# Scaling branch 0's transposed blocks for branch 1, by gate rows repeated with DMA

## The chip, the cores and the metric

The kernel runs on 1 core of one Trainium2 chip. The metric is the device time of the program in microseconds (us). TensorE, VectorE, ScalarE and GpSimd compute; SP (SyncE) and ScalarE also issue the DMAs. On-chip memory (SBUF) has 128 partitions, called rows here.

## The reference

512 samples have 39 fields of 16 channels, looked up in tables of 1000 rows. A gate of 39 numbers a sample weighs the fields. For the plain and for the gated fields all 741 pairs give 16 numbers each; the 23,712 numbers go through a network 400-400-400-1 with batch normalization.

```python
xe = emb[x + OFFSETS[None, :]]                                # 512 x 39 x 16
z = jnp.max(xe, axis=2)
a = relu(relu(z @ sen_w1.T + sen_b1) @ sen_w2.T + sen_b2)     # 512 x 39
x_sen = a[:, :, None] * xe
x_con = concatenate([_bilinear_all(xe, Wb1), _bilinear_all(x_sen, Wb2)], axis=1)
# _bilinear_all(v, W): proj = einsum('bfe,de->bfd', v, W); proj[:, i] * v[:, j] for all i < j
h = x_con
for w, b, g, be in three layers: h = relu(_bn(h @ w.T + b, g, be))
return h @ mw3.T + mb3
```

## The kernel before

The work has two branches: branch 0 on the plain fields, branch 1 on the gated ones. The fields are in five blocks of 8 (the last has 7), so a block has 8 x 16 = 128 rows (112). For each branch and block TensorE **turns** the block (four 128x128 transposes, so that field and channel are rows and the 512 samples columns; `emb_t`, two buffers used in turn) and **projects** it (a matmul with `wb_diag`; `proj_t`). ScalarE copies both out of the accumulation memory (PSUM) and stores them in a scratch tensor in HBM, `blocks`, the turned block twice in a row so that a load can start at any field ("rotation").

The first layer is a sequence of 26 steps a branch, 52 in all, numbered through (n, branch 1 from 26). A step has three or four **tiles** of 128 rows of pair products. VectorE makes `feat` (projection times a rotated block), ScalarE rounds it to `feat_hi`, VectorE takes the rest, `feat_lo`; the weights `w_raw` become `w_hi` (ScalarE) and `w_lo` (VectorE) in the same way. TensorE then does 12 products a tile (4 groups of 128 samples; hi x hi, hi x lo, lo x hi) into four accumulators (lines 1135 to 1137). All step buffers are double: SP loads a step's weights when the step two before has its `w_lo`, ScalarE starts `w_hi` when TensorE has finished the step two before.

Steps of kind "rot" with block J take their second operand from `blocks` (`operands`, line 408, tile `opB`), 1 to 4 slices of 256 KB; steps of kind "diag" take theirs by up to 11 loads (`diag`, tiles `opA`, `opC`), placed in parts some steps earlier. One step, `FROM_CHIP` (the first rotation of block 3 in branch 0), multiplies with `emb_t` directly.

Each engine runs its instructions in the order written. Small work is placed between steps by `beside(plan, after, ...)`; `walk` merges these plans with the steps, and each engine goes through its own list. With `GATE_AFTER = 16`: VectorE takes the maxima over channels after step 15; TensorE has gate stages 0 to 3 after steps 16 to 19 (transposes of the maxima, two matmuls with `sen_w`, transposes back to samples as rows), ScalarE copies of stages 0 to 2 after steps 17 to 19. Then VectorE multiplies block j's untransposed fields by the gate after step 20+j (line 832), and for each block of branch 1 TensorE turns it after step 21+j and projects it after step 22+j; ScalarE's copies and stores follow one step later each. SP's list has the loads of a step and, between steps, the diagonal loads: those of step 26 wait until block 0 of branch 1 has been turned, projected and stored.

Of the kernel before, what the change touches and what calls it, by code (L numbers as in the profile page):

```python
# [78 lines left out]
FROM_CHIP = STEPS.index(("rot", 3, 0))  # L79
# [55 lines left out]
def walk(work_beside):  # L135

    out, n = [], EARLY_STEPS
    while n < NB * NSTEP:
        count = 1
        while (n + count) % NSTEP and STEPS[(n + count) % NSTEP][:2] == STEPS[n % NSTEP][:2] \  # L140
                and n + count - 1 not in work_beside and FROM_CHIP not in (n, n + count):
            count += 1
# [30 lines left out]

def diag_count(n):

    return sum(16 * diag_dmas(m) for m in diag_steps() if EARLY_STEPS <= m <= n)


def operand_count(n):


    return sum(16 for m in range(EARLY_STEPS, n + 1)
               if m % 2 == n % 2 and STEPS[m % NSTEP][0] == "rot" and m != FROM_CHIP)


def build(nc, x_in, xt_in, emb_in, sen_w_in, sen_b_in, wb_in, w0_in, w12_in, w3_in, b3_in, affine_in, y_out):
# [15 lines left out]
    with ctx:  # L202
# [7 lines left out]
        field_base = sb("field_base", [P, BT, FIELDS], i32)  # L210
# [12 lines left out]
        zmax = sb("zmax", [P, BT * FIELDS])  # L223
        gate_all = sb("gate_all", [P, 3, BATCH])
        gate_t = gate_all[0:FIELDS, :, :]
        emb_t = sb("emb_t", [P, 2, BATCH])
        proj_t = sb("proj_t", [P, NB, BLOCKS, BATCH])
        opA = sb("opA", [P, TMAX, BATCH])
# [52 lines left out]
        emb_ps, gate_ps0, gate_ps1 = [bank[6], bank[4]], bank[6], bank[7]  # L281
# [58 lines left out]
        gated = sem("gated")  # L340
# [22 lines left out]
        def block_rows(J):  # L363

            if SLOTS * J < BLOCK_PICKED:
                return halves[:, 0:BT, SLOTS * J:SLOTS * (J + 1), :]
            c = P * J - CHANNELS * BLOCK_PICKED
            return rows_b[:, :, c:c + ROWS[J]].rearrange("p t (f e) -> p t f e", e=CHANNELS)
# [12 lines left out]
        def _(sp):  # L381
# [23 lines left out]
            def operands(br, J, k, s):  # L405

                per = PER_STEP[J]
                sp.dma_start(opB[:, s, 0:per, :], slices(br, J, k * (per * CHANNELS), P, per, CHANNELS)).then_inc(op_in[s], 16)
# [22 lines left out]
            def diag(n, part):  # L431
# [3 lines left out]
                if part == 0:  # L435
                    sp.wait_ge(feat_ready, last_diag(n) + 1)
                    sp.wait_ge(v_stored[J], 16 * (br + 1))
# [6 lines left out]
                else:  # L444
                    sp.wait_ge(v_stored[J - 1], 16 * (br + 1))
# [38 lines left out]
            weights(2, 2, 0, 0)  # L484
            sp.wait_ge(embt_ready, 2)
# [18 lines left out]
            beside_steps = {"diag": diag, "mlp": mlp}  # L504
            for what, *args in walk(BESIDE_SP):
# [7 lines left out]
                def body(i, s):  # L513
                    sp.wait_ge(w_lo_ready, n0 + i - 1)
                    weights(n0 + i, n0, s, i)
                    if kind == "rot" and n0 != FROM_CHIP:
                        sp.wait_ge(feat_ready, n0 + i - 1)
                        sp.wait_ge(v_stored[J], 16 * (br + 1))
                        operands(br, J, k0 + i, s)
# [43 lines left out]
        def _(act):  # L563
            def turn(br, J):
                m, R = br * BLOCKS + J, ROWS[J]
                act.wait_ge(embt_ps_ready, m + 1)
                if m >= 2:
                    o = m - 2
                    if o <= 3:
                        act.wait_ge(feat_ready, (1, 3, 4, FROM_CHIP + 1)[o])  # L570
                    act.wait_ge(v_stored[o % BLOCKS], 16 * (o // BLOCKS + 1))
                    act.wait_ge(proj_ps_ready, o + 1)
                act.activation(emb_t[0:R, m % 2, :], emb_ps[m % 2][0:R, :], ACT.Copy).then_inc(embt_ready, 1)
                if m == 0:
                    return
                if m == 1:
                    return
                act.wait_ge(embt_ready, m + 1)
                act.dma_start(scratch[br, J, 0:2 * R, :].rearrange("(u r) b -> r u b", u=2),
                              emb_t[0:R, m % 2:m % 2 + 1, :].to_broadcast([R, 2, BATCH])).then_inc(v_stored[J], 16)  # L580
# [745 lines left out]
```

## Time and profile before

| | us |
|---|---|
| median of 3 runs | 488.09 (487.64 to 488.88) |
| the profiled execution | 487.94 |
| its span, first to last instruction | 486.1 |
| TensorE busy | 478.6 (98%) |
| VectorE busy | 351.5 (72%) |
| ScalarE busy | 215.5 (44%) |
| granted TensorE clock | 1.0 of full speed |

The profile is of one execution. PE is TensorE, DVE VectorE, ACT ScalarE, POOL GpSimd; SPq and ACTq are the queues that issue DMAs. A matmul's duration overlaps with the next one's, so TensorE's pace is read from the starts. The accumulators' names are those of the memory they reuse (`looked`, `distance`, `tail`). A row of the timeline names start, duration, engine, line, operation, written tile <- read tiles and their shapes; in brackets stands idle time before it and who ended it. 81 MB are moved in the span, 167 GB/s on average.

### The profile page before, as it was taken

The numbers are of one execution on the slowest core, as the hardware profiler recorded it, in microseconds if no ns is written. First come the engines' busy times: TensorE is split into PE (matmuls) and PEld (weight loads), VectorE is DVE, ScalarE is ACT, GpSimd is POOL, SyncE is SP. The second block draws the span as 40 slices with busy tenths as digits, with TensorE's granted clock in tenths as the row PEclk, the third lists the DMA queues.
The fourth block names the chain that finished last, engine by engine and source line by source line (L and its number), as shares of the span: only waits on it lengthen the run. The fifth ranks groups of instructions, "written<-read, shape, count | busy, mean of one in ns | idle before, by whom it ended". The sixth has DMA issues, their size and how long they took to land.

```text
span 486.1 us, 6638 instructions
## 1 busy us (share of the span) xinstructions
PE 478.6 (98%) x2618; PEld 454.7 (94%) x2620; DVE 351.5 (72%) x358; ACT 215.5 (44%) x208; POOL 118.0 (24%) x102
## 2 busy tenths in 40 slices
PE   8999999999999999999999999999999999999997
PEld 5899999999999989999899999999999999999873
DVE  7788897758778865964858877768778785672665
ACT  5874544334444434343535335254434524341564
POOL 7777888878820000000000000000000000000230
DMA  8267878445674571419679976423864552310000
GB/s 221 74 206 235 298 212 284 121 149 179 198 217 160 183 237 46 160 74 317 218 295 335 224 237 187 146 80 137 270 186 159 185 171 89 114 66 1 1 1 0
DMA packets 35690, 81.07 MB, mean 167 GB/s; under 512 B 6050, under 2 KB 9644, under 8 KB 35565
## 3 DMA queue, kind: packets, MB, share of 16 engines
q1 hardware_dynamic: 29361, 73.28, 47.2%
q10 hardware_dynamic: 3616, 6.75, 3.9%
q0 software_dynamic: 2688, 0.69, 1.4%
q8 instruction: 17, 0.28, 0.2%
q14 instruction: 8, 0.07, 0.0%
HBM read 70.41 MB, written 6.62 MB: 158 GB/s over the span
## 4 chain that ended last, share of the span: by engine, by line
PE 83%; DVE 9%; ACT 4%; DMA 2%; issue 1%; SPq 0%; ACTq 0%; DVEq 0%
PE looked L1135 12%; PE looked L1136 12%; PE looked L1137 12%; PE distance L1137 12%; PE distance L1135 12%; PE distance L1136 12%; PE looked L1103 2%; PE looked L1228 2%; DMA opB<-blocks 2%; DVE feat_lo L972 1%; PE distance L1228 1%; DVE feat L894 1%; DVE feat_lo L869 1%; DVE feat L852 1%; DVE halves L813 1%
## 5 line engine op out<-in xcount | busy, mean ns | idle before, releaser
L701 ACT ACTIVATE w_hi<-w_raw 128x1600 fp32r<-128x1600 f32 (+2 forms) x48 | 67.0, 1395 | 161.7 <-PE distance L1137 149.8
L967 DVE TENSOR_TENSOR w_lo<-w_raw,w_hi 128x1600 fp32r<-128x1600 f32 (+4 forms) x61 | 79.7, 1324 | 80.5 <-ACT w_hi L701 80.5
L1135 PE MATMUL looked<-w_hi,feat_hi 128*128 128x400 f32 (+1 forms) x364 | 127.2, 350 | 1.9 <-DVE feat_lo L972 1.5
L1136 PE MATMUL looked<-w_lo,feat_hi 128*128 128x400 f32 (+1 forms) x364 | 125.4, 344 | 0.0
L1137 PE MATMUL looked<-w_hi,feat_lo 128*128 128x400 f32 (+1 forms) x364 | 125.2, 344 | 0.0
L1137 PE MATMUL distance<-w_hi,feat_lo 128*128 128x400 f32 (+1 forms) x364 | 125.0, 343 | 0.0
L1135 PE MATMUL distance<-w_hi,feat_hi 128*128 128x400 f32 (+1 forms) x364 | 125.0, 343 | 0.0
L1136 PE MATMUL distance<-w_lo,feat_hi 128*128 128x400 f32 (+1 forms) x364 | 124.5, 342 | 0.0
L550 POOL DMA_INDIRECT rows_b<-in_emb,table_row x84 | 108.2, 1288 | 25.6 <-issue 25.3
L972 DVE TENSOR_TENSOR feat_lo<-feat,feat_hi 128x2048 fp32r<-128x2048 f32 (+4 forms) x61 | 99.7, 1652 | 1.4 <-ACT feat_hi L703 1.4
L558 POOL TENSOR_TENSOR feat_lo<-feat,feat_hi 100x512 fp32r<-100x512 f32 x6 | 7.8, 1293 | 327.6 <-ACT feat L734 327.6
L703 ACT ACTIVATE feat_hi<-feat 128x2048 fp32r<-128x2048 f32 (+2 forms) x48 | 82.4, 1717 | 7.7 <-DVE feat L852 7.6
L852 DVE TENSOR_TENSOR feat<-proj_t,opB 128x2048 f32<-128x2048 f32 (+3 forms) x48 | 79.5, 1673 | 8.0 <-DMA opB<-blocks 8.0
L1135 PEld LDWEIGHTS looked<-w_hi,feat_hi 128*128 128x128 f32 (+1 forms) x364 | 68.3, 188 | 6.5 <-issue 6.3
L1136 PEld LDWEIGHTS looked<-w_lo,feat_hi 128*128 128x128 f32 (+1 forms) x364 | 68.4, 188 | 0.5 <-issue 0.5
L1137 PEld LDWEIGHTS looked<-w_hi,feat_lo 128*128 128x128 f32 (+1 forms) x364 | 68.4, 188 | 0.0
L1136 PEld LDWEIGHTS distance<-w_lo,feat_hi 128*128 128x128 f32 (+1 forms) x364 | 68.3, 188 | 0.0
L1135 PEld LDWEIGHTS distance<-w_hi,feat_hi 128*128 128x128 f32 (+1 forms) x364 | 68.3, 188 | 0.0
L1137 PEld LDWEIGHTS distance<-w_hi,feat_lo 128*128 128x128 f32 (+1 forms) x364 | 68.2, 187 | 0.0
L852 DVE TENSOR_TENSOR feat<-opA,opC 128x1024 f32<-128x1024 f32 (+4 forms) x11 | 18.0, 1655 | 1.3 <-DMA opC<-blocks 1.3
L1103 PEld LDWEIGHTS looked<-proj_t,opC 125*128 125x128 f32 x128 | 16.8, 192 | 0.9 <-issue 0.3
L1103 PE MATMUL looked<-proj_t,opC 125*128 125x128 f32 x128 | 16.9, 274 | 0.1
(151 smaller groups left out, 298.1 us busy)
## 6 DMA issues: line engine op xcount, KB each, us to landing
w_raw<-in_w SPq DMA_DIRECT2D x30, 800.0 KB
w_raw<-in_w SPq DMA_DIRECT2D x20, 600.0 KB
opB<-blocks SPq DMA_DIRECT2D x29, 256.0 KB, 4.5
opC<-blocks SPq DMA_DIRECT2D x7, 768.0 KB, 5.9
opB<-blocks SPq DMA_DIRECT2D x7, 512.0 KB, 7.2
blocks<-emb_t ACTq DMA_DIRECT2D x6, 512.0 KB, 3.7
opB<-blocks SPq DMA_DIRECT2D x2, 1024.0 KB, 9.1
blocks<-proj_t ACTq DMA_DIRECT2D x7, 256.0 KB, 3.9
```

The costliest lines, as they stand in the source:

```text
L550: pool.indirect_dma_start(rows_b[:, t, CHANNELS * (f - BLOCK_PICKED):CHANNELS * (f - BLOCK_PICKED + 1)], None, emb_in, bass.IndirectOffset ...
L558: pool.tensor_tensor(feat_lo[0:CH, layer, c, :], feat[0:CH, layer, c, :], feat_hi[0:CH, layer, c, :].bitcast(fp32), ALU.subtract).then_inc ...
L701: act.activation(w_hi[0:R, s, 0:T, :], w_raw[0:R, s, 0:T, :], ACT.Copy).then_inc(w_hi_ready, 1)
L703: act.activation(feat_hi[0:R, s, 0:T, :], feat[0:R, s, 0:T, :], ACT.Copy).then_inc(feat_hi_ready, 1)
L852: last = dve.tensor_tensor(dst, first, second, ALU.mult)
L967: last = dve.tensor_tensor(w_lo[0:R, s, a:b, :], w_raw[0:R, s, a:b, :], w_hi[0:R, s, a:b, :].bitcast(fp32), ALU.subtract)
L972: last = dve.tensor_tensor(feat_lo[0:R, s, a:b, :], feat[0:R, s, a:b, :], feat_hi[0:R, s, a:b, :].bitcast(fp32), ALU.subtract)
L1103: last = pe.matmul(out, onehot[:, f % LOOKUPS, b * P:(b + 1) * P], table[:, f, :].rearrange("p (t e) -> p t e", t=TT), start=True, stop=True)
L1135: pe.matmul(out, hi, w_hi[0:R, s, q, :], start=start, stop=False)
L1136: pe.matmul(out, hi, w_lo[0:R, s, q, :], start=False, stop=False)
L1137: last = pe.matmul(out, lo, w_hi[0:R, s, q, :], start=False, stop=False)
L1228: return pe.matmul(dst[c][0:CH, :], weights[0:CH, layer, k, c * CH:(c + 1) * CH], inputs[0:CH, layer, k, :], start=start, stop=stop)
```

## The change

Branch 1's blocks are no longer multiplied before the turn and turned again. Branch 0's turned blocks are multiplied by the gate in the turned form, where a field's gate value must stand in all 16 of its rows: SP repeats each row of the gate (39 rows of 512, in `gate_t[:, 2, :]`) 16 times by five DMAs inside SBUF, one a block, into memory that the untransposed fields have left (`gate_rows`). The turned blocks 0 to 2 come from a new tile `kept` (block 0 copied from `emb_t` in the early steps, 1 and 2 loaded from `blocks` beside steps 11 and 12); 3 and 4 are still in `emb_t` and are scaled in place. The gate starts one step earlier (`GATE_AFTER = 15`), its fourth stage is gone. VectorE scales block J after step 20+J, TensorE projects it after step 21+J, ScalarE stores the scaled block after its step 21+J and the projection after 22+J. In branch 1 the first rotation of block 3 comes wholly from the chip, and of the first rotations of blocks 1 and 2 the first slice. `field_base` shares memory with `zmax`, and the gate's first PSUM bank is another.

```diff
-GATE_AFTER = 16
+GATE_AFTER = 15
 place_block(0, 3, 7)
 place_block(0, 4, 15)
-beside(BESIDE_DVE, GATE_AFTER - 1, "gate", 0)
-for stage in range(4):
+beside(BESIDE_DVE, GATE_AFTER, "peak")
+for J in (1, 2):
+    beside(BESIDE_SP, GATE_AFTER - 5 + J, "keep", J)
+beside(BESIDE_SP, GATE_AFTER + 4, "repeat")
+for stage in range(3):
     beside(BESIDE_PE, GATE_AFTER + stage, "gate", stage)
-    if stage < 3:
-        beside(BESIDE_ACT, GATE_AFTER + stage + 1, "gate", stage)
+    beside(BESIDE_ACT, GATE_AFTER + stage + 1, "gate", stage)
 for J in range(BLOCKS):
-    beside(BESIDE_DVE, GATE_AFTER + 4 + J, "gate", 3, J)
-    place_block(1, J, GATE_AFTER + 5 + J)
+    beside(BESIDE_DVE, GATE_AFTER + 5 + J, "scale", J)
+    beside(BESIDE_PE, GATE_AFTER + 6 + J, "project", 1, J)
+    beside(BESIDE_ACT, GATE_AFTER + 6 + J, "store", J)
+    beside(BESIDE_ACT, GATE_AFTER + 7 + J, "project", 1, J)
...
+        gate_rows = [tile[:, BATCH * c:BATCH * (c + 1)] for tile, c in (
+            (flat(rows_b), 0), (flat(rows_b), 1), (halves.rearrange("p x f e -> p (x f e)"), 0),
+            (halves.rearrange("p x f e -> p (x f e)"), 1), (flat(gate_all), 0))]
+        scaled_rows = [kept[:, J, :] for J in range(3)] + [emb_t[:, J % 2, :] for J in (3, 4)]
...
             weights(2, 2, 0, 0)
+            sp.dma_start(kept[:, 0, :], emb_t[:, 0, :]).then_inc(v_stored[0], 16)
             sp.wait_ge(embt_ready, 2)
...
+            def keep_block(J):
+                sp.wait_ge(v_stored[J], rows_stored(0, J))
+                first = P if J == 1 else 0
+                sp.dma_start(kept[:, J, :], scratch[0, J, first:first + P, :]).then_inc(fetched[J], 16)
+
+            def repeat_gate():
+                sp.wait_ge(z_ready, 2)
+                sp.wait_ge(embt_ps_ready, BLOCKS)
+                sp.wait_ge(gate_ready, 3)
+                for J in range(BLOCKS):
+                    sp.dma_start(gate_rows[J][0:ROWS[J], :], gate_t[SLOTS * J:SLOTS * J + WIDTH[J], 2, :].unsqueeze(1).to_broadcast(
+                        [WIDTH[J], CHANNELS, BATCH])).then_inc(fetched[J], 16)
...
+            def store_scaled(J):
+                act.wait_ge(embt_ready, BLOCKS + J + 1)
+                store(1, J, scaled_rows[J][0:ROWS[J], :].unsqueeze(1))
...
-                if stage == 3:
-                    dve.wait_ge(gate_ps_ready, 4)
...
-                    dve.tensor_tensor(rows, rows, a, ALU.mult).then_inc(gated, 1)
...
+            def scale(J):
+                rows = scaled_rows[J][0:ROWS[J], :]
+                dve.wait_ge(fetched[J], 32 if J in (1, 2) else 16)
+                dve.wait_ge(embt_ready, BLOCKS + J)
...
+                dve.tensor_tensor(rows, rows, gate_rows[J][0:ROWS[J], :], ALU.mult).then_inc(embt_ready, 1)
...
+                own = scaled_rows[J] if br else emb_t[:, J % 2, :]
+                if here and J < 3:
+                    dve.tensor_tensor(feat[:, s, 0:J, :], proj_t[:, br, 0:J, :],
+                                      own.unsqueeze(1).to_broadcast([P, J, BATCH]), ALU.mult)
+                    parts = [(J, T)]
...
-                    for t in range(BT):
-                        last = pe.transpose(gate_ps1[:, t * FIELDS:(t + 1) * FIELDS],
-                                            gate_t[:, 2, t * P:(t + 1) * P], ident[0:FIELDS, 0:FIELDS])
```

## Rows read from the trace of the kernel before

**Rows 1.** Page: busy time by engine; share of the chain by engine.

```profile
PE 478.6 (98%) x2618; PEld 454.7 (94%) x2620; DVE 351.5 (72%) x358; ACT 215.5 (44%) x208; POOL 118.0 (24%) x102
...
PE 83%; DVE 9%; ACT 4%; DMA 2%; issue 1%; SPq 0%; ACTq 0%; DVEq 0%
```

**Rows 2.** TensorE's timeline: first products of steps 16 to 20 and 22 to 27.

```profile
154.37 0.43 PE L1135 MATMUL looked<-w_hi,feat_hi 128*128 128x400 f32 x1
...
162.20 0.43 PE L1135 MATMUL looked<-w_hi,feat_hi 128*128 128x400 f32 x1
...
172.08 0.45 PE L1135 MATMUL looked<-w_hi,feat_hi 128*128 128x400 f32 x1
...
181.99 0.45 PE L1135 MATMUL looked<-w_hi,feat_hi 128*128 128x400 f32 x1
...
191.29 0.45 PE L1135 MATMUL looked<-w_hi,feat_hi 128*128 128x400 f32 x1
...
209.21 0.43 PE L1135 MATMUL looked<-w_hi,feat_hi 112*128 112x400 f32 x1
...
217.07 0.43 PE L1135 MATMUL looked<-w_hi,feat_hi 128*128 128x400 f32 x1
...
227.10 0.43 PE L1135 MATMUL looked<-w_hi,feat_hi 128*128 128x400 f32 x1
...
238.21 0.42 PE L1135 MATMUL looked<-w_hi,feat_hi 128*128 128x400 f32 x1 [0.84 <-DVE feat_lo L972]
...
248.22 0.43 PE L1135 MATMUL looked<-w_hi,feat_hi 128*128 128x400 f32 x1
...
256.06 0.42 PE L1135 MATMUL looked<-w_hi,feat_hi 128*128 128x400 f32 x1 [0.20 <-DVE feat_lo L972]
```

**Rows 3.** Timeline: a projection alone; ScalarE's copies and w_hi.

```profile
107.47 1.02 PE L1066 MATMUL looked<-emb_t,wb_diag 128*128 128x512 f32 x2
...
108.51 0.34 PE L1136 MATMUL looked<-w_lo,feat_hi 128*128 128x400 f32 x1
...
109.78 1.21 ACT L701 ACTIVATE w_hi<-w_raw 128x1200 fp32r<-128x1200 f32 x1 [0.65 <-ACT proj_t L585]
...
172.18 0.68 ACT L596 ACTIVATE gate_all<-tail,sen_b 39x512 f32<-39x512 f32 x1 [5.31 <-PE tail L1079]
...
250.24 1.54 ACT L701 ACTIVATE w_hi<-w_raw 128x1600 fp32r<-128x1600 f32 x1 [0.48 <-ACT emb_t L573]
...
265.13 1.54 ACT L701 ACTIVATE w_hi<-w_raw 128x1600 fp32r<-128x1600 f32 x1 [4.52 <-PE distance L1137]
...
273.86 1.54 ACT L701 ACTIVATE w_hi<-w_raw 128x1600 fp32r<-128x1600 f32 x1 [5.38 <-PE distance L1137]
```

**Rows 4.** SP's issues, time to landing of line 408's at 176.63, VectorE's feature product.

```profile
176.18 0.35 SPq L397 DMA_DIRECT2D w_raw<-in_w  x1
...
176.63 0.39 SPq L408 DMA_DIRECT2D opB<-blocks  x1
...
DMA to landing us min/median/max: 5.4/5.4/5.4
...
219.65 0.38 SPq L413 DMA_DIRECT2D opC<-blocks  x1
...
231.48 2.29 DVE L852 TENSOR_TENSOR feat<-proj_t,opB 128x2048 f32<-128x2048 f32 x1 [6.14 <-DMA opB<-blocks]
```

**Rows 5.** Stretches (us, five engines' busy, clock, DMA share, GB/s); small copies' landing.

```profile
220.00:230.00 10.00, 10.00 (x56) 9.47 (x55) 4.63 (x3) 3.68 (x4) 0.00 (x0) 1.00 1.03 321
...
245.00:250.00 5.00, 5.00 (x28) 4.46 (x28) 1.85 (x1) 1.19 (x2) 0.00 (x0) 1.00 1.03 409
...
274.00:282.00 8.00, 8.00 (x46) 8.00 (x45) 6.30 (x3) 3.20 (x2) 0.00 (x0) 1.00 1.04 204
...
opB<-emb_t SPq DMA_DIRECT2D x1, 32.0 KB, 2.8
...
opB<-emb_t SPq DMA_DIRECT2D x1, 64.0 KB, 2.2
```

More of the change, by code:

```diff
@@ L78 @@
 EARLY_STEPS = len(EARLY)
-FROM_CHIP = STEPS.index(("rot", 3, 0))
+WHOLLY_FROM_CHIP = [br * NSTEP + STEPS.index(("rot", 3, 0)) for br in range(2)]
+FROM_CHIP = WHOLLY_FROM_CHIP + [NSTEP + STEPS.index(("rot", J, 0)) for J in (1, 2)]
 BESIDE_PE, BESIDE_ACT, BESIDE_DVE, BESIDE_SP = {}, {}, {}, {}
@@ L140, in walk @@
         while (n + count) % NSTEP and STEPS[(n + count) % NSTEP][:2] == STEPS[n % NSTEP][:2] \
-                and n + count - 1 not in work_beside and FROM_CHIP not in (n, n + count):
+                and n + count - 1 not in work_beside and not {n, n + count} & set(FROM_CHIP):
             count += 1
@@ L339, in build @@
         gate_ready = sem("gate_ready")
-        gated = sem("gated")
+        fetched = [sem(f"fetched{j}") for j in range(BLOCKS)]
         h0_copied = sem("h0_copied")
@@ L687, in mlp @@
                 act.activation(mlp_hi[0:CH, layer, :, :], mlp_raw[0:CH, layer, :, :], ACT.Copy).then_inc(mlp_hi_ready, 1)
-            beside_steps = {"turn": turn, "project": project, "gate": gate, "mlp": mlp}
+            beside_steps = {"turn": turn, "project": project, "gate": gate, "mlp": mlp, "store": store_scaled}
             for what, *args in walk(BESIDE_ACT):
@@ L834, in product, with peak @@
-            def product(br, kind, J, s, T, R, from_chip, parts):
+            def peak():
+                dve.wait_ge(packed, 1)
+                for j in range(2, BLOCKS):
+                    dve.wait_ge(gathered[j], 16 * BT * GATHERED[j])
+                most = zmax[:, :].rearrange("p (t f) -> p t f", t=BT)
+                dve.tensor_reduce(most[:, :, 0:BLOCK_PICKED], halves[:, 0:BT, 0:BLOCK_PICKED, :],
+                                  AX.X, ALU.max).then_inc(z_ready, 1)
+                dve.tensor_reduce(most[:, :, BLOCK_PICKED:FIELDS], rows_b[:, :, :].rearrange("p t (f e) -> p t f e", e=CHANNELS),
+                                  AX.X, ALU.max).then_inc(z_ready, 1)
@@ L849, in product @@
                         first = proj_t[:, br, a:b, :]
-                        second = emb_t[:, J % 2, :].unsqueeze(1) if from_chip else opB[:, s, 0:1, :]
-                        second = second.to_broadcast([P, b - a, BATCH])
+                        second = (own.unsqueeze(1) if here else opB[:, s, 0:1, :]).to_broadcast([P, b - a, BATCH])
                     last = dve.tensor_tensor(dst, first, second, ALU.mult)
@@ L943, in _ @@
                 if what != "run":
-                    (gate if what == "gate" else mlp)(*args)
+                    {"peak": peak, "scale": scale, "mlp": mlp}[what](*args)
                     continue
@@ L949, in _ @@
                 T, R = TILES[m0], STEP_ROWS[m0]
-                parts = [(0, 2), (2, T)] if br == 0 and n0 <= GATE_AFTER else [(0, T)]
+                parts = [(0, 2), (2, T)] if br == 0 and n0 <= GATE_AFTER + 1 else [(0, T)]
                 if kind == "rot":
@@ L1047, in turn @@
                         pe.wait_ge(packed, 1)
-                if br == 0 and GATHERED[J]:
+                if GATHERED[J]:
                     pe.wait_ge(gathered[J], 16 * BT * GATHERED[J])
-                if br == 1:
-                    pe.wait_ge(gated, J + 1)
                 if m >= 2:
```

100 lines of the change are left out of this document (44 added, 56 removed).

## The prediction

> **What bounds the kernel now.** Read the page first: TensorE is busy 98% of the span and holds 83% of the chain that ended last [rows 1]. Between the early steps and the tail the kernel is a string of steps, each 48 products (36 where a step has three tiles) at a steady pace. The first product of each step [rows 2] gives the price of whatever else TensorE does. A plain step of four tiles takes 8.73 us (ScalarE's w_hi, which waits for TensorE's steps, starts at 265.13 and 273.86 [rows 3]), so 0.182 us a product and 6.55 us for three tiles. What a gap between first products has beyond that is a small operation of TensorE's or a wait. Two of the first products carry a wait for feat_lo, 0.84 and 0.20 us; elsewhere in the part that is changed TensorE is fed in time. So a change pays only where it takes TensorE's own small operations or these two waits away, and it costs wherever it makes step data late.
>
> **1. The gate's stretch.** From [rows 2]: step 16 to 17 takes 7.83 us, 1.28 over three tiles (a projection and the gate's first transposes); 17 to 18 takes 9.88 and 18 to 19 9.91, 1.15 and 1.18 over (a gate matmul each); 19 to 20 takes 9.30, 0.57 over (the four transposes back). The last 0.57 goes. The other three stay and move one step earlier, one gate matmul now right behind a projection: the two pipeline refills beside a gate matmul become one, which I put at 0.15. **Saves 0.7.**
>
> **2. Branch 1's turns.** Before, from the first product of step 20 to that of step 27 [rows 2]: steps 20 and 21 together 17.92 (0.46 over: one turn), then 7.86, 10.03, 11.11, 10.01, 7.84, which are 1.31, 1.30, 2.38, 1.28 and 1.29 over their 36 or 48 products. Sum 8.02. After, five projections stand alone. One alone is in the trace: it starts at 107.47, the second product of its step at 108.51 [rows 3]; less one product that is 0.86. Five are 4.30. The wait of 0.84 goes with its cause: SP stood at the diagonal loads of step 26 until branch 1's first projection was in HBM, so the first of them was issued at 219.65 and step 25's operand came at 231.48 [rows 4]. In the new order that projection runs before step 22 instead of after it, some 7 us earlier; the diagonal loads go out at about 214, step 25's operand lands near 225, and it is wanted near 229. What is late next is ScalarE: after a projection at X it starts w_hi at X+2.3 (109.78 against 107.47 [rows 3]), X+2.6 with a store issued between, and TensorE can start that step 5.82 later (250.24 to 256.06 [rows 2, 3]), at X+8.4. Where the step in between has three tiles TensorE gets there at about X+7.8. That is so for step 23 (loses 0.26, since the refill is then hidden) and step 27 (loses 0.5). **Saves 8.02 - 4.30 - 0.76 = 3.0.**
>
> **3. VectorE.** Five multiplications of a 128x512 block replace five of the same size; the split first rotations add two short instructions at steps 27 and 29. VectorE is busy 72% of the span [rows 1], so all this costs nothing; if that cover were gone it would be 0.3 us. The wait of VectorE for the transposes back goes too, and gives nothing, since step 21 shows no wait.
>
> **4. The early copy of block 0 and the loads of blocks 1 and 2.** One issue on SP in the early steps, where SP next stands waiting for block 1's turn, and two later ones. 256 KB each, beside loads with slack. Cost 0; up to 0.3 if the early copy delays the shifted rows, which VectorE already takes as they land.
>
> **5. The repeated gate rows.** This decides. SP now waits, after step 19's loads, for the third gate result; behind that wait in SP's queue stand step 20's weights and operand, the first diagonal loads of step 22 and step 21's loads. When it ends: before, ScalarE took the first gate matmul's result at 172.18 for 0.68 us [rows 3]; now that matmul lies a step earlier and the second is in its place, later by what the first adds there, 1.15 less 0.15, so the last gate result is there at 172.18 + 1.0 + 0.68 = 173.9. Step 20's weights now go out behind five repeats (four of 256 KB, one of 224: 1.28 MB), at about 176.3, and its operand at 176.8. When step 20's operand is wanted: its first product comes at 191.29 before, 0.7 earlier now, 190.6; step 25 shows 6.73 us from its feature product on VectorE to its first product on TensorE (231.48 to 238.21 [rows 2, 4]), so by 183.9. When it lands: a pair of 800 KB weights and a 256 KB operand, issued at 176.18 and 176.63, was in after 5.4 us, 5.85 from the first issue [rows 4]. Ahead of it now lie 1.28 MB, whose rate no row shows. Upper end of the rate: a stretch full of 128-row transfers, 321 GB/s [rows 5]: 4.0 us, the operand lands at 173.9 + 5.85 + 4.0 = 183.8, no loss. Lower end: the smallest copy from few SBUF rows, 32 KB from 16 rows in 2.8 us [rows 5], is 11.7 GB/s if all of it were transfer, or 5.9 for the 8 rows a repeat reads: an absurd 218 us, since 64 KB landed no slower, but a bound. The nearest row that isn't a 128-row transfer is the load of the second and third layers' weights, 1.25 MB into 100 rows, during which the engines show full busy and 204 GB/s [rows 5]. I take that rate: 1.28 MB in 6.3 us, landing at 186.1 (173.9 + 5.85 + 6.3), **a loss of 2.2**. Step 21's operand, behind 0.93 MB of diagonal loads and another pair, lands some 6 us later and is wanted 10 us later: nothing.
>
> On this the Trainium skill has a rule that speaks against the change. In the 100-row stretch the rate is 204/321 = 0.64 of the full one [rows 5]. DMA: Bandwidth & Descriptors, Rules for kernel authors, says that a transfer whose outermost dimension is under 16 stays on at most that many engines; by its section on the choice of engines 100 rows run on 10 of 16, 0.63, and the trace agrees. For the repeats, 8 outer rows, it gives half rate; that is the first rival.
>
> **Sum.** The profiled run took 487.94 (span 486.1 and 1.8 around it), 0.15 under the median of 488.09. 487.94 - 0.7 - 3.0 + 2.2 = 486.4. At full rate it would be 484.2.
>
> **Rival 1: the repeats run at half rate, no change.** Speaks for it: a repeat reads 8 rows, one per gated field, and the rate fell with the shape in the only row that tests it. Against: the copies inside SBUF in the trace are never slow. 1.28 MB at 160 GB/s is 8.0 us, landing at 187.8, loss 3.9: 487.94 - 3.7 + 3.9 = 488.1.
>
> **Rival 2: the source rows are the limit, slower.** Each repeat reads the same 8 rows 16 times over. If those rows sit behind two ports that each pass what one DMA engine passes, 409/16 = 25.6 GB/s in the fullest stretch [rows 5], a repeat takes 5.1 us and five 25.6, since each reads its own small group and they queue in order. Step 20's operand then lands at 173.9 + 5.85 + 25.6 = 205.4, 21.5 late; with the other engines' shares of the loads already in, about 20: 504. It decides from the point where the repeats hold under some 135 GB/s together, for then the loss passes the 3.7 saved by more than 0.3%. For it: nothing in the trace reads so much from so few rows. Against: nothing in the trace shows a port's limit either, as 32 and 64 KB from 16 and 32 rows landed in 2.8 and 2.2 us [rows 5], all of it latency as far as can be seen. In the Trainium skill, SBUF — State Buffer, Door 1: The DMA port swizzle, partitions 0 to 3 share one port and 4 to 7 the next, and 27.6 GB/s were measured on one; an estimate from that page is 4.7 us a repeat and a result near 502; no row of this trace tests it.
>
> **Rival 3: the wait at step 25 only moves.** If branch 1's first projection is not stored earlier, because ScalarE reaches it late, the wait at step 25 stays, 2.38 - 1.30 = 1.1 us of part 2: 486.4 + 1.1 = 487.5. Against: ScalarE is busy 44% of the span [rows 1], and the projection moves by a whole step.
>
> **Chances.** Forecast (rate between 204 and 321 GB/s) 0.40, rival 1 0.20, rival 2 0.33, rival 3 and the like 0.07. A measurement of this kernel tells 0.3%, 1.5 us, from no change. Faster (under 486.6) is the forecast's case, 0.40; same is rivals 1 and 3, and a few hundredths less for repeats between the two rates, 0.24; slower is rival 2 and that remainder, 0.36. Time 486.4. Its own range is 484.0 to 488.5; as a third of the chance lies with rival 2, the range that holds 8 in 10 reaches to it: 484.0 to 504.5.
>
> **What would show it.** The gap from step 19's to step 20's first product: 8.7 if part 5 costs nothing, 11 by the forecast, near 13 by rival 1, near 29 by rival 2, with VectorE's feature product of step 20 put down to the DMA of opB. The time from issue to landing of the five repeats: about 8 us or less for the last by the forecast, 25 by rival 2. Part 1: no 39-row transposes on TensorE. Part 2: gaps between first products of 8.0, 9.2, 9.6, 9.6 and 7.7 from step 22 on, and no wait at step 25. The prediction is wrong if TensorE waits somewhere else after step 27, or if step 20 waits for its weights and not for the operand.

## The result, and the profile after

The changed kernel takes 503.06 us (median of 4 runs, 502.10 to 503.43) against 488.00 (4 runs, 487.64 to 488.88): a ratio of 1.0307, 95% interval 1.0295 to 1.0319. It is 3.1% slower. The forecast was 486.4; rival 2, the one on the slow side, gave 504. The profiled execution took 503.43, 15.5 more than the 487.94 of before.

The page of the changed kernel: busy time by engine, granted TensorE clock and GB/s in 40 slices, shares of the chain.

```profile
PE 478.6 (95%) x2596; PEld 454.9 (91%) x2596; DVE 351.3 (70%) x360; ACT 212.6 (42%) x203; POOL 119.2 (24%) x102
...
PEclk9999999999999997599999999999999999999999
...
GB/s 236 67 224 252 251 285 227 96 181 169 267 178 184 48 72 204 169 193 238 214 256 253 248 202 194 171 111 131 207 218 144 220 155 124 86 88 1 1 0 1
...
PE 82%; DVE 8%; ACT 3%; SPq 3%; DMA 2%; issue 1%; ACTq 0%; DVEq 0%
```

TensorE shows the same busy time, 478.6 us as in [rows 1], in a span of 501.6 instead of 486.1. That it is the same is two changes that cancel: the run with one repeat a step (below), which has no such wait, shows 476.1, and the rest are products at a lower clock. There is one hole: slices 14 and 15 (from 163 to 188 us) move 48 and 72 GB/s, and right behind them the clock falls. SP's queue, 0% of the chain before [rows 1], has 3% of it.

The timeline of the changed kernel around step 20: SP's issues (L527 the repeats, L406 weights, L417 operand), VectorE's feature product, TensorE.

```profile
173.81 1.42 SPq L527 DMA_DIRECT2D rows_b<-gate_all  x2
175.28 8.78 SPq L527 DMA_DIRECT2D halves<-gate_all  x2
184.10 3.64 SPq L527 DMA_DIRECT2D gate_all<-gate_all  x1
187.79 2.00 SPq L406 DMA_DIRECT2D w_raw<-in_w  x1
189.90 3.23 SPq L417 DMA_DIRECT2D opB<-blocks  x1
...
199.24 1.54 ACT L731 ACTIVATE w_hi<-w_raw 128x1600 fp32r<-128x1600 f32 x1 [22.28 <-DMA w_raw<-in_w]
...
200.55 2.29 DVE L888 TENSOR_TENSOR feat<-proj_t,opB 128x2048 f32<-128x2048 f32 x1 [21.27 <-DMA opB<-blocks]
...
181.78 0.34 PE L1165 MATMUL looked<-w_hi,feat_hi 128*128 128x400 f32 x1
...
207.25 0.67 PE L1165 MATMUL looked<-w_hi,feat_hi 128*128 128x400 f32 x1 [16.59 <-DVE feat_lo L1008]
...
209.72 0.54 PE L1166 MATMUL distance<-w_lo,feat_hi 128*128 128x400 f32 x1
210.06 0.54 PE L1167 MATMUL distance<-w_hi,feat_lo 128*128 128x400 f32 x1
```

Read it from the top. The first two repeats are issued in 0.7 us each. The next two take SP 4.4 us each, the last 3.6, and even the weights behind them 2.0: the instruction that issues a DMA stands still itself. In the run without the repeats (below) the issues of step 20's weights and operand take 0.33 and 0.38 us, here 2.00 and 3.23, so what holds them up is the repeats in front of them. So step 20's operand is issued at 189.90 where the prediction had 176.8. It is in SBUF at 200.55 and was wanted at 183.9. TensorE then waits 16.59 us, and its first 16 products then start some 0.333 us apart (the last two rows), where the pace is 0.182.

The same stretch in windows: five engines' busy time, granted clock, DMA share, GB/s.

```profile
175.00:180.00 5.00, 5.00 (x30) 5.00 (x29) 4.10 (x2) 1.96 (x2) 0.00 (x0) 1.00 0.45 50
180.00:185.00 5.00, 5.00 (x29) 5.00 (x28) 0.00 (x0) 0.00 (x0) 0.00 (x0) 1.00 0.46 77
185.00:190.00 5.00, 5.00 (x30) 5.00 (x29) 0.00 (x0) 0.00 (x0) 0.00 (x0) 1.00 0.39 95
...
200.00:205.00 5.00, 0.00 (x0) 0.00 (x0) 4.21 (x3) 2.68 (x2) 0.00 (x0) 0.50 1.01 264
205.00:210.00 5.00, 2.75 (x8) 2.78 (x9) 3.43 (x3) 1.54 (x1) 0.00 (x0) 0.50 0.57 143
```

While the first repeats run, the DMA engines are busy 45% and move 50 GB/s. The share is a mean over 16 engines. It looks as if two things were wrong at once: about half of the engines take no part, and those that do move little. The window doesn't say which engines work; the runs below with more outer rows test it. The clock after TensorE's idle stretch is 0.50 of full speed, 1.2 GHz.

The account of 15.5: the wait moves step 20's first product from 190.50 (where step 19's products end) to 207.25, +16.75; 16 products at half clock, 16 x (0.333 - 0.182) = +2.4; the savings of parts 1 and 2, -3.6.

### The profile page after: what moved, and what is told of

The parts are those of the page before. It is cut to its first block, busy times and chain, and to the rows that moved or that the text cites. A ratio compares the mean times of both kernels' runs of the same rounds, so it can differ in the third digit from the quotient of the medians.

```text
span 501.6 us, 6557 instructions
## 1 busy us (share of the span) xinstructions
PE 478.6 (95%) x2596; PEld 454.9 (91%) x2596; DVE 351.3 (70%) x360; ACT 212.6 (42%) x203; POOL 119.2 (24%) x102
## 4 chain that ended last, share of the span: by engine, by line
PE 82%; DVE 8%; ACT 3%; SPq 3%; DMA 2%; issue 1%; ACTq 0%; DVEq 0%
PE looked L1165 12%; PE looked L1166 12%; PE looked L1167 12%; PE distance L1167 12%; PE distance L1165 12%; PE distance L1166 12%; SPq L527 3%; DMA opB<-blocks 2%; PE looked L1258 2%; PE looked L1133 2%; DVE feat_lo L1008 1%; PE looked L1100 1%; PE distance L1258 1%; DVE feat L930 1%; DVE feat_lo L905 1%
## 5 line engine op out<-in xcount | busy, mean ns | idle before, releaser
L1165 PE MATMUL looked<-w_hi,feat_hi 128*128 128x400 f32 (+1 forms) x364 | 129.1, 355 | 17.7 <-DVE feat_lo L1008 17.3
L576 POOL DMA_INDIRECT rows_b<-in_emb,table_row x84 | 109.4, 1303 | 25.6 <-issue 25.3
L888 DVE TENSOR_TENSOR feat<-proj_t,opB 128x2048 f32<-128x2048 f32 (+3 forms) x47 | 76.1, 1637 | 23.5 <-DMA opB<-blocks 23.5
L615 ACT ACTIVATE proj_t<-looked 128x512 f32<-128x512 f32 (+1 forms) x9 | 5.4, 597 | 31.4 <-PE looked L1100 31.4
```

The costliest lines, as they stand in the source:

```text
L576: pool.indirect_dma_start(rows_b[:, t, CHANNELS * (f - BLOCK_PICKED):CHANNELS * (f - BLOCK_PICKED + 1)], None, emb_in, bass.IndirectOffset ...
L888: last = dve.tensor_tensor(dst, first, second, ALU.mult)
L1165: pe.matmul(out, hi, w_hi[0:R, s, q, :], start=start, stop=False)
```

## The experiments

Thirteen runs. Their question: why do five repeats of 256 KB (the last 224; 1.28 MB together) hold the queue for so long? Theory A is few source partitions, theory B 8 outer rows and so half of the DMA engines, theory C the place of SP's wait for the gate. One measure serves all: from the issue of the first repeat to VectorE's feature product of step 20, less the 5.65 us that the loads of step 20 take alone. It is called the **price in the queue**. For the changed kernel it is 200.55 - 173.81 - 5.65 = 21.1 us.

**No repeats.** The five DMAs are left out, SP's wait for the gate is kept; scaling uses what stands in that memory, so the gate is missing from the output.

```diff
                 sp.wait_ge(gate_ready, 3)
-                for J in range(BLOCKS):
-                    sp.dma_start(gate_rows[J]..., gate_t[..., 2, :]...)
```

> The changed kernel without its five repeats; SP still waits for the last gate result and VectorE multiplies with whatever lies in the memory of the gate rows, so the gated branch's numbers are not computed. Theory A (the repeats themselves hold the DMA engines and the queue because each reads the same 8 rows of SBUF): the 3.7 us saved on TensorE are left, 484.2, and step 20 starts 8.7 after step 19. Theory C (SP's wait is the cost, step 20's loads are late in any case): still near 500.

Measured: 485.01 us (484.49 to 485.36; before in the same comparison 487.86), ratio 0.9941 (0.992 to 0.9961). The trace of this run, SP's issues of step 20 and VectorE:

```profile
175.03 0.33 SPq L406 DMA_DIRECT2D w_raw<-in_w  x1
175.45 0.38 SPq L417 DMA_DIRECT2D opB<-blocks  x1
...
180.68 2.29 DVE L887 TENSOR_TENSOR feat<-proj_t,opB 128x2048 f32<-128x2048 f32 x1 [0.24 <-DMA opB<-blocks]
```

The rest of the change brings 2.9 us, and the wait for the gate alone costs TensorE nothing at step 20 (180.68 - 175.03 = 5.65, the loads' own time). Theory C falls; the 18 us are the repeats'.

**Source rows apart.** The second gate matmul's weights and bias are laid out so that its result for field i of block J stands in partition 4i + J (block 4: 32 + 4i). A repeat still reads 8 rows, now in every fourth partition.

```diff
-    ... gate_t[SLOTS * J:SLOTS * J + WIDTH[J], 2, :].unsqueeze(1).to_broadcast([WIDTH[J], CHANNELS, BATCH])
+    ... gate_all[gate_row(SLOTS * J):gate_row(SLOTS * J + WIDTH[J] - 1) + 1:4, 2, :].unsqueeze(1).to_broadcast([WIDTH[J], CHANNELS, BATCH])
```

> The same five repeats with 8 source rows each, but the second gate matmul puts a block's fields four partitions apart (rows J, J+4, ..., J+28; block 4 in rows 32, 36, ...), so that the 8 rows lie in 8 groups of four partitions instead of two. Theory A (rows 0 to 3 share one port, 4 to 7 the next): a repeat no longer shares, the five take 6 to 8 us instead of 24, result 486 to 488. Theory B (8 outer rows put a transfer on 8 engines and that alone makes it slow): unchanged, 503.

Measured: 494.14 us, ratio 1.0128 (1.0106 to 1.0149). The trace of this run: first four of SP's repeats, and VectorE.

```profile
174.65 1.42 SPq L533 DMA_DIRECT2D rows_b<-gate_all  x2
176.12 1.84 SPq L533 DMA_DIRECT2D halves<-gate_all  x2
...
191.91 2.29 DVE L894 TENSOR_TENSOR feat<-proj_t,opB 128x2048 f32<-128x2048 f32 x1 [11.79 <-DMA opB<-blocks]
```

Its window of the repeats (five engines' busy time, clock, DMA share, GB/s):

```profile
175.00:180.00 5.00, 5.00 (x29) 5.00 (x28) 3.97 (x2) 2.80 (x2) 0.00 (x0) 1.00 0.44 125
```

The price is 11.6 us: of the repeats nothing but the partitions of the source changed, and 9.5 us went. The rate rises from 50 to 125 GB/s, but the share of busy engines stays at 0.44. So theory A holds for about half, and what is left looks like theory B.

**Repeats from HBM.** The gate is stored in a scratch tensor in HBM and repeated from there, 8 outer rows as before.

```diff
+    sp.dma_start(gate_hbm, gate_t[:, 2, :]).then_inc(gate_stored, 16)
+    sp.wait_ge(gate_stored, 16)
-    sp.dma_start(gate_rows[J]..., gate_t[...]...)
+    sp.dma_start(gate_rows[J]..., gate_hbm[SLOTS * J:SLOTS * J + WIDTH[J], :]...)
```

> The gate rows are first stored to HBM (80 KB), SP waits for that, and the five repeats read each row 16 times from there; 8 outer rows as before, the same writes into SBUF. Theory A: the source is no SBUF port any more, the repeats take about 8 us; with some 3 us for the store and its wait the result is 489 to 492. Theory B: as slow as before, 503 plus 3.

Measured: 494.19 us, ratio 1.0133 (1.0104 to 1.0161). The trace of this run, SP's store and first repeats, VectorE:

```profile
173.97 0.33 SPq L528 DMA_DIRECT2D gate_rows<-gate_all  x1
177.40 1.31 SPq L531 DMA_DIRECT2D rows_b<-gate_rows  x2
...
192.57 2.29 DVE L892 TENSOR_TENSOR feat<-proj_t,opB 128x2048 f32<-128x2048 f32 x1 [13.12 <-DMA opB<-blocks]
```

The store and its wait take 3.4 us, and the price is 192.57 - 177.40 - 5.65 = 9.5. With no source partitions in SBUF the repeats are still slow: theory A alone doesn't explain the 11.6 of the run before.

**The repeats on GpSimd's queue,** crowded rows as in the change. SP no longer waits for the gate and doesn't stand behind the repeats.

```diff
-beside(BESIDE_SP, GATE_AFTER + 4, "repeat")
...
 @block.gpsimd
+            pool.wait_ge(gate_ready, 3)
+            for J in range(BLOCKS):
+                pool.dma_start(gate_rows[J]..., gate_t[..., 2, :]...).then_inc(repeated[J], 16)
```

> The repeats, unchanged, are issued by GpSimd in its own queue; SP waits for nothing and issues step 20's loads right after step 18's w_lo. Theory A with the queue as the way in which it hurts: the repeats still take some 24 us, but the loads are no longer behind them and most of the 16.6 us wait at step 20 goes; 484 to 488. If instead the slow repeats hold the DMA engines against every queue alike, step 20 or 21 still waits several us and the result is over 490.

Measured: 485.23 us (484.75 to 485.81, 6 runs), ratio 0.9953 (0.9939 to 0.9967), faster than both kernels. The trace of this run, SP's loads of steps 20 and 21, VectorE at step 21:

```profile
167.43 0.33 SPq L406 DMA_DIRECT2D w_raw<-in_w  x1
...
177.76 3.78 SPq L417 DMA_DIRECT2D opB<-blocks  x1
...
193.01 2.29 DVE L888 TENSOR_TENSOR feat<-proj_t,opB 128x2048 f32<-128x2048 f32 x1 [4.43 <-DMA opB<-blocks]
```

Step 20's loads are issued at 167.43, ahead of the repeats, and nothing waits for them. The slow transfers are still felt: SP's issue of step 21's operand at 177.76 takes 3.78 us, and VectorE stands 4.43 us for it, at 193.01. TensorE shows no wait at step 20 or 21.

**16 outer rows from HBM,** and **16 outer rows in SBUF.** In the first the gate is stored twice side by side (39 x 2 rows). In the second the gate matmul gives each row twice, copy u in partition 8(2i + u) + J. Either way a repeat has 16 rows (14 for block 4) read 8 times each.

```diff
-    ... gate_t[SLOTS * J:SLOTS * J + WIDTH[J], 2, :].unsqueeze(1).to_broadcast([WIDTH[J], CHANNELS, BATCH])
+    ... gate_all[J:8 * (2 * WIDTH[J] - 1) + J + 1:8, 2, :].unsqueeze(1).to_broadcast([2 * WIDTH[J], CHANNELS // 2, BATCH])
```

> As the repeats from HBM, but the gate is stored twice side by side (39 x 2 rows), so that each repeat has 16 outer rows, read 8 times each, instead of 8 read 16 times. Theory B (a DMA stays on as many engines as it has outer rows, so 8 rows use half the chip's 16): from HBM the five repeats and the loads behind them took 15.2 us from the first repeat's issue to step 20's operand against 5.65 without repeats, so 9.5 for the repeats; with all engines that halves to some 5, and TensorE's wait of 8.4 us ahead of step 20 falls to about 4: 494.2 - 4.5 = 489.7, less up to 2.4 if the half clock after the wait goes too, so 487.5 to 490. Rival (a copy that reads one source row again and again is slow for its reading, whatever engines it has): no change, 494 to 495.

> As the changed kernel, on SP's queue and inside SBUF, but the second gate matmul gives each gate row twice, copy u of field i of block J in partition 8*(2*i+u)+J, so that a repeat has 16 outer rows read 8 times each, spread over all partitions; that matmul's weights come by one more load of 20 KB. With 8 spread rows the repeats cost 17.2 - 5.65 = 11.6 us in the queue. Theory B (8 rows use half of the engines): 16 rows halve that to 5.8, the wait of 7.1 us ahead of step 20 falls to 1.3, and with it the 2.3 us of the half clock: 494.1 - 5.8 - 2.3 = 486.0, range 485 to 488. Rival (what is left after spreading is the repeated reading itself or the writing): 493 to 495.

Measured: from HBM 493.34 us (491.66 to 494.31), ratio 1.0112 (1.0088 to 1.0135), price 189.80 - 177.69 - 5.65 = 6.5 instead of 9.5 (that profiled execution took 491.66); in SBUF 491.71 us, ratio 1.0079 (1.0054 to 1.0104), price 189.06 - 174.51 - 5.65 = 8.9 instead of 11.6. The window of the repeats of the run in SBUF:

```profile
175.00:180.00 5.00, 5.00 (x29) 5.00 (x29) 4.09 (x2) 2.66 (x2) 0.00 (x0) 1.00 0.75 163
```

And TensorE's first product of step 20 there:

```profile
195.77 0.67 PE L1175 MATMUL looked<-w_hi,feat_hi 128*128 128x400 f32 x1 [4.41 <-DVE feat_lo L1016]
```

The share of busy engines rises from 0.44 to 0.75, so more engines work with more outer rows, and the price falls by 3.0 and 2.7 us. (The reads of each row fall from 16 to 8 at the same time; no run separates the two.) The 3.0 hang on one execution, the fastest of its kernel: by the medians the two kernels with repeats from HBM are 0.85 us apart, and their times overlap. In SBUF the kernels' times don't overlap, with medians 2.4 apart. But the expectation was half of the price, and it fell by a third and a quarter; both results lie 3 to 6 us above what was expected. Even the wait of 4.4 us is followed by products at half clock. The Trainium skill, DMA: Bandwidth & Descriptors, Why a DMA increments its semaphore by 16 and not by 1, has a copy run on the largest number of engines up to 16 that divides the outermost sizes of both sides: 8 with 8 rows, 16 with 16. The trace agrees: 0.44 is near a half, and the 0.75 is near the 0.77 that plain copies of 128 rows show in the same window (below).

**TensorE kept busy in the wait.** The changed kernel, with 37 matmuls between steps 19 and 20 whose result nobody reads (the trace counts two for each); TensorE's loop over the steps is broken at step 20 to make room for them.

```diff
...
+    for _ in range(37):
+        pe.matmul(bank[7][:, 0:2 * P], wb_diag[:, 0, :], wb_diag.rearrange("p g e -> p (g e)"), start=True, stop=True)
```

> The changed kernel, with 37 matmuls of 256 columns, whose result nobody reads, on TensorE between steps 19 and 20 (37 x 0.427 = 15.8 us, the wait being 16.6). Their own end is ahead of step 20's data, so they cost nothing. If the half clock of step 20's first 16 products comes of the idle stretch before them, those products run 0.18 apart and 16 x (0.333 - 0.182) = 2.4 us come back: 503.1 - 2.4 = 500.7. If the clock is low for another reason, 503.1 stays; if the dummies end late, up to 504.

Measured: 500.49 us (500.05 to 502.07), ratio 1.026 (1.0234 to 1.0286). The trace of this run, TensorE between steps 19 and 20:

```profile
190.65 16.13 PE L1210 MATMUL tail<-wb_diag 128*128 128x256 f32 x74
206.67 0.42 PE L1165 MATMUL looked<-w_hi,feat_hi 128*128 128x400 f32 x1
206.93 0.34 PE L1166 MATMUL looked<-w_lo,feat_hi 128*128 128x400 f32 x1
207.11 0.34 PE L1167 MATMUL looked<-w_hi,feat_lo 128*128 128x400 f32 x1
```

The step's products run 0.18 apart from the first on, the mean clock is 1.000 instead of 0.983, and 2.6 us came back by the medians (3.0 between the two profiled executions, of which 0.6 is that the first product comes at 206.67 and not at 207.25). This wait of TensorE costs more than its length: the idle stretch makes the clock fall, and that has a price of its own of some 2.4 us.

**Both remedies together,** rows apart and GpSimd's queue.

> Both remedies together: the repeats issued from GpSimd's queue (485.23 with the crowded source rows) and their 8 source rows spread over the partitions. Alone on GpSimd's queue the loads of step 20 go ahead of the repeats and nothing waits at step 20; step 21's operand still landed late, 4.4 us of VectorE's idle time, without a wait on TensorE. If nothing of TensorE's time hangs on the repeats any more, the result is the same, 485.2 within 0.5; if the slow repeats still cost something there, it falls to 484.5.

Measured: 484.59 us (484.48 to 485.63), ratio 0.9932 (0.9911 to 0.9953). VectorE's idle time ahead of step 21 is gone and SP's issue takes 1.90 instead of 3.78 us. The time is 0.6 under that of the fourth run, in another comparison and within the spread of both: no difference is shown.

**One repeat a step.** The repeats exactly as in the change, crowded rows and SP's queue, but each behind the loads of its own step.

```diff
-beside(BESIDE_SP, GATE_AFTER + 4, "repeat")
...
 for J in range(BLOCKS):
+    beside(BESIDE_SP, GATE_AFTER + 5 + J, "repeat", J)
     beside(BESIDE_DVE, GATE_AFTER + 5 + J, "scale", J)
```

> The five repeats of the changed kernel as they are (crowded rows, SP's queue), but not together ahead of step 20's loads: repeat J stands behind the loads of step 20+J, so SP waits for the gate at about 173.9 with step 20's loads already out (at about 167.5), and between two repeats go the loads of a step. Theory (the cost is that 21 us of slow transfers stand ahead of loads that are wanted in 5): a repeat of 4 to 5 us delays the loads behind it by that much, and these have about 8 us of slack, so TensorE waits nowhere: 485.0, like the repeats on GpSimd's queue (485.2), range 484.5 to 486. Rival (the slow repeats hurt by themselves wherever they stand, as each still blocks SP and the engines): TensorE waits for feat_lo in several of steps 21 to 25, 488 or more.

Measured: 484.74 us (484.32 to 485.40, 6 runs; before 487.81), ratio 0.9937 (0.9921 to 0.9952). The trace of this run: SP's issues from step 20's loads to step 21's, VectorE's first scaling, TensorE at steps 22 and 27.

```profile
167.30 0.33 SPq L406 DMA_DIRECT2D w_raw<-in_w  x1
167.73 0.38 SPq L417 DMA_DIRECT2D opB<-blocks  x1
173.95 0.71 SPq L526 DMA_DIRECT2D rows_b<-gate_all  x1
174.76 0.39 SPq L423 DMA_DIRECT2D opC<-blocks  x1
175.21 3.20 SPq L428 DMA_DIRECT2D opA<-blocks  x1
...
187.76 0.68 DVE L863 TENSOR_TENSOR kept<-kept,rows_b 128x512 f32<-128x512 f32 x1
...
208.09 1.02 PE L1099 MATMUL looked<-kept,wb_diag 128*128 128x512 f32 x2
...
252.48 0.42 PE L1164 MATMUL looked<-w_hi,feat_hi 128*128 128x400 f32 x1 [0.38 <-DVE feat_lo L1007]
```

The queue still backs up behind the crowded repeats (a small load issued just after the first takes 3.20 us), and the kernel is 3.1 us faster than before. Moving one line of SP's plan takes away 18 us. Nothing had forced the five repeats together: block 0's is wanted at 187.76, the others 9, 16, 29 and 36 us later (scalings at 196.49, 203.92, 216.32 and 223.73).

**Controls: plain copies.** In the place of the repeats five copies of the same size into the same memory, from 128 (112) different rows of `proj_t`, or from the turned blocks in HBM. The gate is missing from the output.

```diff
-    sp.dma_start(gate_rows[J][0:ROWS[J], :], gate_t[...]...)
+    sp.dma_start(gate_rows[J][0:ROWS[J], :], proj_t[0:ROWS[J], 0, J, :])
```

> Control: in the place of the five repeats five plain copies of the same size, 128 (112) different rows of proj_t in SBUF, into the same memory (the output leaves the gate out: projections stand in its place). 16 rows read 8 times each cost 8.9 us in the queue. If that is the repeated reading, plain copies run at the full rate, 321 GB/s, 4.0 us: step 20's operand at 174.5 + 5.65 + 4.0 = 184.2, wanted by about 184.6, no wait: 485. If every copy inside SBUF of this kind has that rate (144 GB/s), it is in at 189.1, TensorE waits 4.4 and runs at half clock behind it: 491.5.

> Control: in the place of the five repeats five plain loads of the same size from the turned blocks in HBM (128 or 112 different rows; the output leaves the gate out). The repeats from HBM cost 9.5 us in the queue with 8 outer rows and 6.5 with 16. If 4 us is the price of 1.28 MB at the full rate, the operand is in at 184.2 and nothing waits: 485.0. If loads of this size into these rows cost 6.5 whatever they read, it is in at 186.7, 2.1 late: 487 to 488.

Measured: 486.02 us (484.52 to 488.58), ratio 0.9962 (0.9941 to 0.9983); from HBM 486.27 us (485.75 to 489.61), ratio 0.9979 (0.996 to 0.9998). The trace of the first: SP's issue, VectorE, TensorE.

```profile
174.63 1.15 SPq L528 DMA_DIRECT2D rows_b<-proj_t  x2
...
185.56 2.29 DVE L888 TENSOR_TENSOR feat<-proj_t,opB 128x2048 f32<-128x2048 f32 x1 [5.53 <-DMA opB<-blocks]
...
192.28 0.42 PE L1165 MATMUL looked<-w_hi,feat_hi 128*128 128x400 f32 x1 [0.87 <-DVE feat_lo L1008]
```

And its window of the copies:

```profile
175.00:180.00 5.00, 5.00 (x30) 5.00 (x29) 4.07 (x2) 2.71 (x2) 0.00 (x0) 1.00 0.77 271
```

Both prices are 5.3 us (240 GB/s), neither the 4.0 of the full rate nor the 8.9 or 6.5 of the repeats: each expectation had two ends, and the measurement fell between them. 5.3 is the lowest price measured for 1.28 MB at this place, and it costs TensorE 0.9 already.

**Every second row.** As the second run, with the 8 rows in every second partition instead of every fourth.

> The middle dose of the spread: the 8 source rows of a repeat stand in every second partition instead of next to each other (price in the queue 21.1 us, 503.1) or in every fourth (11.6 us, 494.1). If four neighbouring partitions share one way out and the two groups of the crowded rows are what limits them, every second row makes four groups, twice the rate: 21.1 / 2 = 10.6, so no longer than the 11.6 that remains with eight groups, at most 12.8 (1.28 MB at 4 x 25 GB/s): 494 to 495.5. If the groups were wider (eight partitions), the 16 partitions of a repeat would still be two groups: 503. If the price fell smoothly with the distance, it would be about 16 us, 498.5.

Measured: 495.07 us, ratio 1.0139 (1.0122 to 1.0156). The trace of this run, first repeats and VectorE:

```profile
174.71 1.42 SPq L533 DMA_DIRECT2D rows_b<-gate_all  x2
...
192.90 2.29 DVE L894 TENSOR_TENSOR feat<-proj_t,opB 128x2048 f32<-128x2048 f32 x1 [12.71 <-DMA opB<-blocks]
```

The price is 12.5: next to each other 21.1, every second 12.5, every fourth 11.6. Doubling the groups of four partitions from two to four nearly halves the price, doubling them again hardly matters. So it is no smooth fall with the distance. The expectation overlooked one thing: groups of eight partitions would make the same steps (one, two and four of them). The next run tells these apart.

**Every seventh row.** As the run with 16 outer rows in SBUF, copy u in partition 7(2i + u) + J instead of 8(2i + u) + J. "The page's port map" in the expectation is that of the Trainium skill, SBUF — State Buffer, Door 1: The DMA port swizzle: four neighbouring partitions have one port, and partitions 0 to 31 share theirs with those 32 further on, as 64 to 95 do, so every eighth partition reaches 8 of 16 ports and every seventh 13 to 15.

```diff
-    ... gate_all[J:8 * (2 * WIDTH[J] - 1) + J + 1:8, 2, :]...
+    ... gate_all[J:7 * (2 * WIDTH[J] - 1) + J + 1:7, 2, :]...
```

> As the run with 16 outer rows inside SBUF (every eighth partition, price in the queue 8.9 us against 5.3 of plain copies, 491.7), but copy u of field i of block J in partition 7*(2*i+u)+J. By the page's port map the rows in every eighth partition sit on 8 of 16 ports, those in every seventh on 13 to 15. Theory (the crowding of source rows on ports is the rest of the price): the 3.6 us above plain copies fall to about 1 (the repeats from HBM with 16 outer rows cost 1.2 above plain), the operand comes some 2.5 us earlier, TensorE's wait of 4.4 falls to about 2 and the half clock behind it with it: 491.7 - 2.5 - 1.8 = 487.4, range 486.5 to 489.5. Rival (reading one SBUF row again and again costs this by itself): 491 to 492.

Measured: 487.56 us (486.66 to 488.70, 10 runs), ratio 0.9997 (0.9984 to 1.001). The trace of this run:

```profile
175.25 1.28 SPq L535 DMA_DIRECT2D rows_b<-gate_all  x2
...
186.29 2.29 DVE L896 TENSOR_TENSOR feat<-proj_t,opB 128x2048 f32<-128x2048 f32 x1 [5.58 <-DMA opB<-blocks]
...
193.01 0.42 PE L1175 MATMUL looked<-w_hi,feat_hi 128*128 128x400 f32 x1 [0.91 <-DVE feat_lo L1016]
```

The price is 186.29 - 175.25 - 5.65 = 5.4, that of plain copies, in an execution that took 486.71. (By the medians the kernel stays 1.5 us over the one with plain copies from SBUF. Four of its ten runs show a mean clock of 0.996 and take 488.5 us or more; the trace is of one at 1.000, and what the others lose stays open.) The same rows, the same 8 reads of each, the same 16 outer rows; only one partition of distance less. So reading a row 8 times costs nothing that shows here, and the last 3.5 us of the price hang on which partitions are read. Groups of eight neighbours fall with it: every eighth partition reaches each of the 16 such groups, every seventh no more, and it is every eighth that is slow. What fits is the Trainium skill's map with its sharing 32 partitions apart. It would also explain why 16 outer rows in every eighth partition brought so little: each of the 8 ports then serves two rows instead of one. With 16 outer rows on 13 to 15 ports the price is less than half of the 11.6 with 8 outer rows on 8 ports. One thing stays open: with the price taken as the time of the transfers, 4 ports passed 25.6 GB/s each (1.28 MB in 12.5 us), and 8 ports with 16 outer rows 18 each (in 8.9).

All prices together; the ports are those of the Trainium skill's map (SBUF — State Buffer, Door 1):

| source of a repeat | outer rows | ports | price, us | kernel, us |
|---|---|---|---|---|
| 8 neighbouring partitions (the change) | 8 | 2 | 21.1 | 503.06 |
| every second | 8 | 4 | 12.5 | 495.07 |
| every fourth | 8 | 8 | 11.6 | 494.14 |
| every eighth | 16 | 8 | 8.9 | 491.71 |
| every seventh | 16 | 13 to 15 | 5.4 | 487.56 |
| HBM (and 3.4 us for the store) | 8 | - | 9.5 | 494.19 |
| HBM, stored twice | 16 | - | 6.5 | 493.34 |
| plain copy from SBUF, HBM | 128 | all, - | 5.3, 5.3 | 486.02, 486.27 |
| one a step on SP, crowded | 8 | 2 | hidden | 484.74 |

## Why the prediction was wrong, point by point

**Part 1, gate's stretch: held.** Step 20's first product would have come at 190.50 in the changed kernel (at 190.64 in the run with one repeat a step) against 191.29 [rows 2]: 0.65 to 0.8 saved, 0.7 predicted.

**Part 2, branch 1's turns: held.** From step 20's to step 27's first product the run with one repeat a step takes 252.48 - 190.64 = 61.84 against 64.77 [rows 2]: 2.93 saved, 3.0 predicted. In the changed kernel the gaps from step 22 on are 8.0, 9.3, 9.6, 9.6 and 7.5; 8.0, 9.2, 9.6, 9.6 and 7.7 were predicted. The wait of 0.84 at step 25 is gone, so rival 3 falls. The late start of step 27 is there, as a wait of 0.38.

**Parts 3 and 4, VectorE and the early loads: nothing, as predicted.** VectorE's busy time is 351.3 against 351.5 [rows 1], and the whole saving of the run with one repeat a step came out at 3.6 between the profiled executions (487.94 - 484.32) and 3.1 by the medians, where 3.7 was the sum, so little place is left for a cost.

**Part 5, the repeated gate rows: the step that failed.** Its start was right: SP's repeats begin at 173.81, 173.9 predicted; "wanted by 183.9" was too, as 6.70 us lie between the feature product and step 20's first product (200.55 to 207.25), and 190.50 - 6.70 is 183.8. What failed is the choice of the rate. I took 204 GB/s from the 100-row load of weights [rows 5] as the nearest row, and so 6.3 us; the repeats held the queue for 21.1 us, 1.28 MB at 61 GB/s, and the term that was put at 2.2 us of loss came to 16.75 of wait and 2.4 of clock, for which the sum had no term. That load comes from HBM, so it says nothing of source partitions, and it has 100 outer rows: the prediction itself put it on 10 of 16 engines and a repeat on 8, and still gave the repeat the rate of the 10. It named both things that made the repeats slow, 8 outer rows and two groups of neighbouring source partitions, as its rivals, but put the largest chance, 0.40, on a row that had neither. The small copies that it held against rival 2 (32 and 64 KB in 2.8 and 2.2 us [rows 5]) were each row read once: 64 KB at the 50 GB/s of the repeats take 1.3 us, less than the 2.2 that the copy took, so they couldn't have told.

**Rival 1, half rate: true as a mechanism, not as the result.** Engines are busy 0.45 in the stretch. Where the source isn't crowded, the repeats with 8 outer rows cost 9.5 (HBM) and 11.6 us (8 ports), and those with 16 cost 6.5 (HBM) and 5.4 (13 to 15 ports): near half at best. Alone it would have brought the kernel to some 494 (494.14 with the rows in every fourth partition, one to a port), more than the 488.1 of rival 1, and not to 503.

**Rival 2, the source rows: this is what happened,** with the sign, and nearly the time (504 against 503.06). The time owes something to two errors that cancel. It put the operand at 205.4, or some 20 us late; it came at 200.55, 16.65 late, as the repeats cost 21.1 us and not 25.6. (As transfer time that would be 30 GB/s for each of two ports; the trace shows 50 GB/s together at first and up to 95 later, so the rate of a port isn't measured cleanly here.) And it had no price for the clock, 2.4 us. The gap from step 19's to step 20's first product, 29 by rival 2, is 207.25 - 181.78 = 25.5. With the rows in every second partition the price of 12.5 us makes 25.6 GB/s for each of four ports, the figure that rival 2 took from the fullest stretch [rows 5]. The Trainium skill, SBUF — State Buffer, Door 1: The DMA port swizzle, has 27.6 GB/s measured on one port, and this agrees.

**The range** from 484.0 to 504.5 held 503.06, since it was drawn to the slow rival; the likeliest time and the likeliest sign were wrong. The prediction priced the repeats only by when they end. It didn't see what the plan could do about it: that block 0's gate rows are wanted at 188 and block 4's at 224, so that nothing had to stand ahead of step 20's loads.

## What to carry to other kernels

Before several slow or unpriced transfers are put on a queue, look at what stands behind them and when each is wanted: the same five DMAs cost 18 us in one block ahead of a step's loads and nothing when one goes behind each step's loads. Price a DMA by its shape on both sides: a broadcast from few neighbouring partitions is limited by their ports and by its few outer rows, whatever its bytes say, and no 128-row or 100-row transfer of the same trace is evidence for it. When a wait of TensorE is long (4.4 us or more here), add the half-clock products behind it.

## What the runs showed of the hardware that was not expected

An instruction that issues a DMA can itself stand for 3 to 4.5 us behind slow transfers (4.4 us each in the changed kernel, 3.78 for a load on SP while the slow repeats were on GpSimd's queue), so a slow transfer on one queue delays issues on another. Each of TensorE's idle stretches at step 20 from 4.4 to 16.6 us was followed by 9 to 16 products at 1.2 GHz; behind those of 0.9 us the products kept their 0.18 us. And the source partition matters at equal bytes, outer rows and reads: from every eighth to every seventh partition the price of the repeats went from 8.9 to 5.4 us and the kernel from 491.7 to 487.6.
